# Two-layer row kernel: PE row 0's base products between the logits of rows 3 and 4, and a new order of splits, mask and weight loads in the start

**Profiler page.** One profiled execution on the slowest core, in us unless ns is written; L12 is line 12 of the kernel. 1 busy time (PEld: TensorE's weight loads), 2 busy tenths in 40 slices (PEclk: granted clock), 3 DMA queues, 4 the chain that ended last, 5 costly groups with the idle time before them and its releaser, 6 DMA issues.

```text
span 1125.2 us, 28931 instructions
## 1 busy us (share of the span) xinstructions
PE 1112.6 (99%) x6655; PEld 992.8 (88%) x6655; DVE 886.7 (79%) x1863; ACT 731.4 (65%) x1679; POOL 716.1 (64%) x895
## 2 busy tenths in 40 slices
PE   9989999999999999999999999999999999999997
PEld 8778998898898898899889889889889988988986
DVE  6777877887877787787788787778778778878776
ACT  5666666666667666666666666766666666666663
POOL 6666676666667667667666666766766766665560
PEclk9999999999999999999999999999999999999999
DMA  7665434434444444543434444444354344344320
GB/s 237 216 182 138 121 96 120 120 103 126 118 104 119 118 120 97 125 120 96 120 120 105 125 117 110 114 118 119 99 125 120 96 120 121 87 106 112 100 79 30
DMA packets 199627, 132.80 MB, mean 118 GB/s; under 512 B 153640, under 2 KB 157992, under 8 KB 199600
## 3 DMA queue, kind: packets, MB, share of 16 engines
q1 hardware_dynamic: 194048, 114.90, 38.0%
q0 software_dynamic: 5120, 16.78, 5.3%
q10 hardware_dynamic: 432, 0.80, 0.2%
HBM read 123.99 MB, written 8.40 MB: 118 GB/s over the span
## 4 chain that ended last, share of the span: by engine, by line
PE 92%; DVE 3%; DMA 2%; SPq 2%; issue 1%; ACT 0%; DVEq 0%; ACTq 0%
PE bT L582 12%; PE bO L426 9%; PE bO L427 9%; PE bO L428 9%; PE bQ L428 8%; PE bQ L426 8%; PE bQ L427 7%; PE two_banks L427 6%; PE two_banks L428 6%; PE two_banks L426 6%; PE bK L428 3%; PE bK L426 3%; PE bK L427 3%; PE bW L557 2%; DMA xT_scratch<-pt 1%
## 5 line engine op out<-in xcount | busy, mean ns | idle before, releaser
L734 ACT ACTIVATE pt<-bT 128x512 fp32r<-128x512 f32 x321 | 190.8, 595 | 199.8 <-PE bT L582 199.8
L1177 DVE CUSTOM_DVE_ANT_0 pr<-two_banks,mask,small 128x640 f32<-128x640 f32 x256 | 225.4, 880 | 56.4 <-PE two_banks L428 52.6
L1039 DVE TENSOR_TENSOR pt<-bT,pt 128x512 fp32r<-128x512 f32 x321 | 220.0, 687 | 46.0 <-ACT pt L734 40.3
L871 ACT ACTIVATE pr<-pr,small 128x640 f32<-128x640 f32 x256 | 211.3, 825 | 6.5 <-DVE small L1177 6.5
L1505 POOL TENSOR_SCALAR small<-small 128x1 f32<-128x1 f32 x64 | 15.1, 236 | 251.1 <-ACT kwork L864 250.8
L582 PE MATMUL bT<-ident,pr 128*128 128x128 f32 x1280 | 171.1, 273 | 0.6 <-ACT pr L871 0.6
L426 PE MATMUL two_banks<-kT,qT 128*128 128x320 f32 x512 | 163.0, 318 | 2.3 <-DVE small L1177 1.2
L427 PE MATMUL two_banks<-kT,qT 128*128 128x320 f32 x512 | 158.0, 309 | 0.0
L428 PE MATMUL two_banks<-kT,qT 128*128 128x320 f32 x512 | 157.8, 308 | 0.0
L582 PEld LDWEIGHTS bT<-ident,pr 128*128 128x128 f32 x1280 | 147.0, 140 | 9.8 <-DVE pt L1039 1.0
L426 PE MATMUL bO<-pt,vs 128*128 128x512 f32 x315 | 123.4, 392 | 1.3 <-DVE acc L1199 0.7
(11 more groups left out here) (286 smaller groups left out, 2825.8 us busy)
## 6 DMA issues: line engine op xcount, KB each, us to landing
xs<-xT_scratch SPq DMA_DIRECT2D x62, 512.0 KB, 4.6
kraw<-in_kc SPq DMA_DIRECT2D x1024, 16.0 KB
mask<-mask_scratch SPq DMA_DIRECT2D x64, 256.0 KB, 3.8
rope<-rope_scratch SPq DMA_DIRECT2D x62, 256.0 KB, 4.0
wraw<-in_wo SPq DMA_DIRECT2D x31, 256.0 KB, 2.6
wraw<-in_wq SPq DMA_DIRECT2D x28, 256.0 KB, 2.7
wraw<-in_wkv SPq DMA_DIRECT2D x28, 128.0 KB, 2.4
out<-acc SPq DMA_DIRECT2D x8, 256.0 KB, 2.7
```

The lines of the kernel that those rows point to most:

```text
L734: return nc.scalar.activation(dst, src, ACT.Copy)
L871: nc.scalar.activation(pr[:, h, :], pr[:, h, :], ACT.Exp, bias=mins[:, h:h + 1], scale=-1.0, accum_out=sums[:, m, h:h + 1]).then_inc(exp_d ...
L1039: return nc.vector.tensor_tensor(dst, src, hi.bitcast(FP32), ALU.subtract)
L1177: nc.vector.tensor_tensor_reduce(out=pr[:, h, :].rearrange("p (a n) -> p a n", a=2), in0=bS, in1=mask[:, m, :].rearrange("p (a n) -> p a n ...
```

**Timings so far.**

| what | value |
|---|---|
| median of 3 runs | 1126.4 us (1126.3 to 1127.17) |
| the profiled execution | 1127.08 us |
| its span | 1125.2 us |
| TensorE busy | 1112.6 us (99%) |
| VectorE, ScalarE, GpSimd busy | 886.7, 731.4, 716.1 us |
| granted TensorE clock | 1.00 in every stretch of 10 us up to 110 us |
| TensorE busy from 0 to 10, 10 to 20, 20 to 30, 30 to 40 us | 8.81, 9.03, 9.45, 9.53 us |
| from 40 to 50, 50 to 60, 60 to 70, 70 to 80, 80 to 90 us | 9.91, 9.83, 8.94, 8.32, 9.36 us |
| from 90 to 100, 100 to 110 us | 10.00, 10.00 us |
| from 1100 us to the end of the span | 19.45 us |

**Task.**

```python
# layer 0, per row
base = x @ W.T
logits = x @ Wr.T + 5.0 * one_hot(language_id, 8)
topw, topi = top_k(logits, 2)
gates = sum(one_hot(topi) * softmax(topw)[..., None])
x = x + base + 2.0 * einsum(h, gates, B)        # h = x @ A.T, per expert

# layer 1, per row and key head
q, k, v = x @ Wq.T, x @ Wk.T, x @ Wv.T
q, k = rope(rmsnorm(q, q_norm_w)), rope(rmsnorm(k, k_norm_w))
k_all, v_all = concat(k_cache[block_table], k), concat(v_cache[block_table], v)   # 512 + 128 keys
o = softmax(where(valid, q @ k_all.T / sqrt(128), -1e30)) @ v_all
x = x + o @ Wo.T
```

**Patch.** The diff does five things. On PE, `base(0)` moves between `h_products(3)` and `h_products(4)`. On GpSimd the rests of the first key and value weights, which followed the gates, now follow the cosine arguments with the other rests. On SyncE the mask of group 1 and the weights of the next head are issued ahead of the keys of group 2, and the next weights after those stand between the stores of rows 6 and 7. In the first group the query turn moves ahead of the last scores and the turn of row 6 behind two turns of probabilities, the third turn of probabilities moves into the turn that follows, and the lists of ScalarE and VectorE are put in a matching order: `q_add` ahead of the third `head_min`, `x1_hi(6)` and `x1_lo(6)` later, `wqkv_take(0)` ahead of `probs_hi(0, 0, 2)`.

```diff
--- before.py
+++ after.py
@@ -359,17 +359,18 @@
                     load_x(b, j)
                     load_tables(b, j)
                     first = isinstance(t, int) and t == 0
-                    if first and j == 1:
-                        load_next_wqkv(t + 1)
+                    if first and j == 0:
+
+                        sp.wait_ge(first_wo_lo, REP)
+                        load_mask(1, 1)
+                        load_wqkv(0)
                     wait(sp, kc_lo, g + 1)
                     load_keys((t + 1) // PAIRS, b, j)
                     if first and j == 0:
-
-                        sp.wait_ge(first_wo_lo, REP)
-                        load_wqkv(0)
-                        load_mask(1, 1)
-                        for b2 in range(4, ROWS):
+                        for b2 in range(4, ROWS - 1):
                             store_x1(b2)
+                        load_next_wqkv(1)
+                        store_x1(ROWS - 1)
                     if j == 0 and wqkv_on and not first:
                         load_next_wqkv(t + 1)
                     if j == 1 and wo_on:
@@ -622,6 +623,7 @@
                 for j in range(j0, 2):
                     scores(t, j, 0)
                     if isinstance(t, int) and t == 0:
+                        probs_T(0, 0, 2)
                         x1_T(7)
                     out_proj(t, j, 3, False, -2)
                     probs_T(t, j, 3, -1)
@@ -652,22 +654,24 @@
                 x1_T(4)
                 x1_T(5)
                 scores(0, 0, 2)
-                x1_T(6)
                 kv_proj(0, 0, True)
+                q_T(0, 0)
+                scores(0, 0, 3)
                 probs_T(0, 0, 0)
                 probs_T(0, 0, 1)
-                scores(0, 0, 3)
-                q_T(0, 0)
-                probs_T(0, 0, 2)
+                x1_T(6)
 
 
             pe.wait_ge(zeros_ready, 1)
             for i in range(WARM):
                 nc.tensor.matmul(bW[:, 0:P], kwork[:, 0, :], kwork[:, 0, :], start=True, stop=True)
-            for b in range(ROWS):
+            for b in range(4):
                 h_products(b)
             pe.wait_ge(ident_ready, 1)
-            for b in range(4):
+            base(0)
+            for b in range(4, ROWS):
+                h_products(b)
+            for b in range(1, 4):
                 base(b)
             gated_T(0)
             gated_T(1)
@@ -932,16 +936,16 @@
                 x1_hi(4)
                 x1_hi(5)
                 k_cache_hi(0, 0)
-                x1_hi(6)
-                probs_hi(0, 0, 0)
                 exps(0, 0, 2)
-                probs_hi(0, 0, 1)
                 q_T_hi(0, 0)
                 values_new_hi(0, 0)
+                probs_hi(0, 0, 0)
                 exps(0, 0, 3)
+                probs_hi(0, 0, 1)
+                x1_hi(6)
                 kv_out(0, 0)
+                wqkv_take(0)
                 probs_hi(0, 0, 2)
-                wqkv_take(0)
 
             def turn(t, wqkv_on, wo_on, j0=0):
                 for j in range(j0, 2):
@@ -1282,20 +1286,21 @@
                 head_min(0, 0, 1)
                 q_sum(0, 0)
                 k_new_lo(0, 0)
+                q_add(0, 0)
+                head_min(0, 0, 2)
                 x1_lo(4)
                 x1_lo(5)
-                head_min(0, 0, 2)
-                q_add(0, 0)
-                probs_lo(0, 0, 0)
                 head_min(0, 0, 3)
                 q_T_lo(0, 0)
+                probs_lo(0, 0, 0)
+                probs_lo(0, 0, 1)
                 x1_lo(6)
-                probs_lo(0, 0, 1)
-                probs_lo(0, 0, 2)
 
             def turn(t, j0=0):
                 for j in range(j0, 2):
                     head_min(t, j, 0)
+                    if isinstance(t, int) and t == 0:
+                        probs_lo(0, 0, 2)
                     probs_lo(t, j, 3, -1)
                     probs_lo(t, j, 4, -1)
                     if isinstance(t, int) and t == 0:
@@ -1553,11 +1558,8 @@
             pool.wait_ge(h_done, ROWS)
             nc.gpsimd.memset(mask[:, 0, CACHE:KEYS], 0.0).then_inc(tail_clear, 1)
 
-            pool.wait_ge(c_hg, 2)
-            for i in range(NKV):
-                first_rest(i)
             pool.wait_ge(cosarg_ready, 1)
-            for i in range(NKV, NF):
+            for i in range(NF):
                 first_rest(i)
             k_cache_lo(-1, 1)
             k_scale(-1, 1)
```

**Estimate beforehand.** The prediction took TensorE to bound the kernel, busy 1112.6 of 1125.2 us. Zero for the start, 0.6 us lost and 1.6 won made it 1.0 us faster: 1125.4 us, range 1123.4 to 1127.2.

**After the run.** Change in run time: -0.16%.

| | before | after |
|---|---|---|
| median of 20 runs each | 1126.97 us (1125.72 to 1129.15) | 1125.01 us (1124.70 to 1126.14) |
| the profiled execution | 1127.08 us | 1125.34 us |
| its span | 1125.2 us | 1123.2 us |

The ratio is 0.9984, 95% interval 0.9977 to 0.9990, so the change saves 1.8 us (0.0016 of 1127), between 1.1 and 2.6 us.

A forecast was written before the change was run, and what follows sets the result against it.

The forecast's parts named there:

- The start counts zero: Before the first group: row 0's base products fill PE's wait for row 4, later gates cost it back; net 0 us.
- A loss in the first group: Up to the values (turned probabilities times v) of group 0: PE waits at later turns (transpositions), starting them about 0.6 us later.
- The gain behind it: From 73 to 90 us: early mask and next weights free most of 1.7 us of idle time, 1.6 us won.
- within 0.2%: Whole kernel: time stays within 0.2% of before, chance 0.66, against 0.28 faster and 0.06 slower.
- the way to slower: First group: ScalarE's new order holds the turns of probabilities 2 us more than counted, nothing comes back, 1128.8 us; slower 0.06.

**Why the prediction was right, and which term of it was off.**

**The main cause.** The gain comes from SyncE's new order alone. With only that order changed the kernel saved 3.4 us (ratio 0.9970, 0.9959 to 0.9980), more than the whole change with 1.8 us (0.9984, 0.9977 to 0.9990). The mask of group 1, issued ahead of sixteen key loads, brings VectorE to its key rope 1.62 instead of 0.79 us ahead of GpSimd's query products, and its first operation takes 0.32 instead of 3.49 us. The next weights (`load_next_wqkv(1)`), issued at 69.77 instead of 74.94 us, end a wait of ScalarE of 2.00 us. The mask, moved with only the first weights (`load_wqkv(0)`), saved 2.0 us (ratio 0.9982, 0.9973 to 0.9991), 1.57 in its trace; the next weights alone saved 1.5 us (0.9987, 0.9978 to 0.9996), and of the 1.94 us in its trace 0.85 came behind the third scores of group 1, where these weights are taken.

**The start counts zero: right.** The prediction put 2.83 us of base products into a 1.02 us wait, had the logits of the last rows end 1.8 us later, a wait of 1.5 us for the gates, an angle product of 0.7 instead of 3.37 us, and low-rank products at most 0.4 us earlier. Measured: 1.79 us later at the start of row 4's logits and 1.69 at the end of row 7's, a wait of 1.74 us, 0.69 us, and the low-rank products 0.05 us later. The 1.79 is in part luck: the base products took 3.58 and not 2.83 us, since they now wait for their own weights, and the first rows' logits happened to be done about 0.5 us sooner. The prediction also had GpSimd's six rests in a row hold nothing up: its next query products start at 43.72 against 43.60 us. The third scores of group 0 start at 58.64 against 58.56 us, and with the moves of the start alone the kernel ran at a ratio of 1.0000 (0.9991 to 1.0009), so the zero is shown to within 1 us. Moving PE's products without GpSimd's rests costs time: with only these rests back behind the gates, the third scores started 1.14 us later.

**A loss in the first group: right in sign, smaller than said.** The prediction had the values of group 0 start 0.6 us later; they start 0.38 us later. Of its waits, that for q turned shrank to 0.64 us (0.4 said), that at the turn of row 7 is 0.49 us (1 said) and that at the fifth turn of probabilities 0.32 us (0.9 said). A wait of 0.35 us ahead of group 2's key and value products was not foreseen.

**The gain behind it: the mechanism in the main right, the size too small.** This is the term that was mis-sized. The prediction had the early mask put the key rope ahead of GpSimd's query products; by the listed starts it stood ahead of them already, by 0.79 us, and what the mask gave was a longer lead. The next weights were issued 5.2 us earlier (6 said). The prediction took 1.6 us, nearly all of the idle time that PE's busy sums leave from 73 to 90 us. From the values of group 0 to those of group 1 the kernel takes 16.62 us (72.63 to 89.25) instead of 19.33 (72.25 to 91.58): 2.71 us won. The idle times beside PE's matmuls, 0.46, 0.47 and 0.64 us, come to 1.57 us, because the listed length of a matmul runs past the start of the next (0.39 us each at a spacing of 0.23), so part of every wait counts as busy. The starts show it: group 3's key and value products to the turn behind them take 2.24 us before (82.09 to 84.33) and 1.43 after (80.62 to 82.05), 0.81 us for a listed wait of 0.64. In the same way 1.49 us went at the key turn and the third scores (listed 0.46 and 0.47), and 0.31 us from the third scores to q's turn, where the timeline lists no wait at all.

**The sum.** 1.0 us faster was predicted (1125.4 us), 1.8 us was measured (1125.01 us): 0.4 instead of 0.6 lost and 2.7 instead of 1.6 won in the traces, which makes 2.3 us at the values of group 1 and 2.0 us in the spans. That the time came within 0.4 us of the forecast is in part luck: the prediction started from a median of 3 runs, 1126.4 us, and the 20 runs gave 1126.97. The two medians of 20 runs differ by 1.96 us, so a gain 1.0 us too small stood on a start 0.6 us too low. The ratio of 0.9984 lies within 0.2%, the case that was given the most weight, though near its edge, and the interval (0.9977 to 0.9990) reaches past it. The time named for the way to slower, 1128.8 us, does not add up: 1126.4 with 0.6 and 2 us on it is 1129.0.

**What the prediction didn't separate.** It treated the new lists as the fit to the new loads. They are a cost: with only SyncE's order changed the values of group 0 started 12.89 us after the third scores of that group, with the whole change 13.99 us. And the new lists without SyncE's order were slower than the kernel before (ratio 1.0013, 1.0004 to 1.0022), since the third rest of the probabilities then stands behind the minimum that needs the mask, and PE waited 2.04 us. How fast the lists could be made with the loads in place was not tried, nor is the smallest lead shown that keeps the key rope short.

**What to carry to other kernels.**

When one queue issues everything, ask of each small transfer who waits for it, and put it ahead of a run of sixteen issues that nobody needs yet: moving a mask of 256 KB, and the first weights with it, ahead of the keys was worth 2.0 us (in the whole change the mask left SyncE at 54.47 instead of 64.52 us), while the new order of the compute lists cost time. Size a wait by the distance between the starts of two fixed instructions, not by the idle time that the profile lists. And when a change holds several reorderings, time them one by one: here one part alone saved 3.4 us and the whole 1.8.

**What the runs showed of the hardware.**

- A VectorE operation with two inputs in SBUF can last through GpSimd's products. The key rope's first product (128x128) took 3.49 us at 72.20 us, until 75.69, beside two GpSimd products listed from 72.99 to 75.53 us, and 0.32 us when it started 1.62 us ahead of them. The 128x64 sum of the same chain took 3.38 us with the next weights moved alone, listed 0.73 us ahead of the products (71.21 and 71.94), against 0.23 us in the kernel after. In the kernel after the last sum of the chain still kept its length at 0.86 us ahead (71.88 and 72.74). In these traces, then, leads of 0.73 and 0.79 us were too short and one of 0.86 was enough; why operations are held before GpSimd's listed start is not shown, and spans on GpSimd are rough. Others beside the same GpSimd products kept their length. Timelines of DVE and POOL, after:

```profile
73.03 0.88 DVE L1181 CUSTOM_DVE_ANT_0 pr<-two_banks,mask,small 128x640 f32<-128x640 f32 x1 [0.93 <-PE two_banks L429]
73.84 0.68 DVE L1225 TENSOR_REDUCE small<-qwork 128x4 f32<-128x512 f32 x1
...
72.74 1.29 POOL L1482 TENSOR_TENSOR qwork<-qwork,rope 128x512 f32<-128x512 f32 x1 [0.26 <-issue]
74.00 1.28 POOL L1483 TENSOR_TENSOR qwork<-qwork,rope 128x512 f32<-128x512 f32 x1
```

  The minimum reads one of its inputs from PSUM and the sum over heads has one input; both kept 0.88 and 0.68 us. The Trainium skill, page "SBUF — State Buffer", section "Who interferes with whom", says that a VectorE instruction with two SBUF inputs contends with a GpSimd instruction that reads SBUF, and that a reduction does not. These traces agree: 3.49 against 0.32 us for the one kind, 0.68 us for the other. The Trainium skill, page "SBUF — State Buffer", section "Summary: rules for kernel authors", says that the second of the two to issue blocks until the first finishes. Here, by the listed starts, the VectorE operation of 3.49 us came first and was held through two GpSimd products in a row. In the run with GpSimd's first rests put back behind the gates, the two shared the delay: VectorE's operations took 1.78 and 1.40 us, GpSimd's two rests 2.98 us (2.53 alone).

- A long wait of TensorE cost more than itself. In the run with the new lists alone, PE waited 2.04 us. Windows of that run:

```profile
68.00:69.00 1.00, 0.00 (x1) 0.00 (x0) 0.51 (x1) 0.89 (x3) 1.00 (x2) 1.00 1.01 387
69.00:70.00 1.00, 0.00 (x0) 0.00 (x0) 0.99 (x3) 0.00 (x0) 0.83 (x3) 0.89 1.06 397
70.00:71.00 1.00, 0.96 (x5) 0.96 (x6) 0.00 (x0) 0.00 (x0) 0.49 (x3) 0.50 0.59 221
71.00:72.00 1.00, 1.00 (x4) 0.81 (x4) 0.80 (x2) 0.81 (x2) 0.83 (x1) 0.50 0.07 27
72.00:73.00 1.00, 1.00 (x4) 0.80 (x3) 1.00 (x2) 0.80 (x2) 0.28 (x1) 0.50 0.09 33
```

  The columns are the window, its length, the busy times of PE, weight load, DVE, ACT and POOL with the number of instructions, the granted clock, the DMA share and GB/s. PE did nothing from 68 to 70 us. The clock was 0.50 (1.2 GHz) from 70 to 73 us, and q's products took 3.96 us (70.81 to 74.77) instead of 2.83 (67.75 to 70.58 before). So 1.1 us was lost behind the wait in these products alone, which is part of what the new lists without the new loads cost. The stretch from 20 to 30 us of the kernel after, which holds PE's wait of 1.74 us, has a granted clock of 1.00.

- The runs spread less with SyncE's new order. With it alone they lay within 0.7 us over 8 runs, the kernel before within 4.3 us over 30 on the same chip. On the other chip it was 2.1 us over 12 runs with the mask and the first weights moved, 4.1 us over 12 with the next weights moved, and 5.3 us over 23 for the kernel before. That the spread comes from when the mask lands is not shown, and the numbers of runs differ.
